# A decoder layer on eight cores: x loaded in two queues, w_qkv in two transfers, the bias lines after the turning of x, and GpSimd's extra work inside the attention

## The chip, the cores and the metric

The kernel runs as one program on the 8 cores of one Trainium2 chip. The time is the device time in microseconds of the slowest core. Engines are called as the profile calls them: PE (TensorE matmuls, PEld its weight loads), DVE (VectorE), ACT (ScalarE), POOL (GpSimd), SP (SyncE, which here only issues DMAs). ACTq, SPq and so on are the instruction queues of those engines; DMAs are issued from SP and from ACT.

## The reference

One decoder layer on x (4 batch entries, 512 rows, 256 channels), float32 throughout:

```
h  = layernorm(x)
x  = x + softmax(q k^T / 4 + bias(k - q)) v @ w_proj^T + b_proj      # 16 heads of 16 channels
x  = x + mLSTM(layernorm(x), ctx, ctx)                               # 4 heads of 64, gates from x and ctx
f  = layernorm(x)
x  = x + block(f)       # one-head attention over 256 channels, then 8 experts 256 -> 1024 -> 256,
                        # all of them, weighted by a softmax of 8 gates
```

`q, k, v = h @ w_qkv^T`. `bias` is a relative position bias: a table of 32 buckets x 16 heads, looked up by the bucket of the distance, so that for one head it depends on k - q alone.

## The kernel before

**Split.** Two cores share one batch entry. Both compute the first attention and the mLSTM part for all 512 rows; from the last block on each handles its 256 rows. Rows lie on partitions in 4 tiles of 128 (`TT = 4`). The first attention ends some 90 us into the span, and the experts (`mixing_part`) fill the rest; the change is in `attention_part` alone.

**Order.** There is no scheduler: each engine has its own program, written out by hand in `sync`, `gpsimd`, `scalar`, `tensor` and `vector`, and runs it strictly in order. They meet on semaphores (`wait_ge`, `then_inc`). A wait therefore holds back all that stands behind it on that engine.

**The start.** SP issues the four x tiles (L226), then w_qkv (L227), waits for w_qkv (L228), then issues w_proj and b_row (L230) and ctxT, gate_raw and gate_row (`load_first`, L809 to L811). ACT issues the bias table and `onehot` (L343, L344): `onehot` holds, for each of the 32 buckets, which of 1024 distances fall in it. DVE takes row statistics of each x tile (`statistics`, L622 to L625), ACT makes 1/std for two tiles at a time (`rstd_of`, L299 to L301), and DVE normalises (`normalise`, L630). PE transposes the normalised tiles (`turn_x`, L396) and ACT and DVE copy them out in a rounded high part and a low part (`copy_xT` L306, L697), since products are made as high x high + low x high + high x low in the fp32r form. Likewise POOL rounds w_qkv in four pieces (L267; pieces 0 to 2 hold the q and k columns, piece 3 the v columns) and DVE makes the low parts (`weights_low`, L691).

**The bias lines.** ACT rounds `onehot` (L349). PE multiplies the table with it (`bias_lines`, L411): 16 heads x 1024 distances. ACT copies that to SBUF (L354) and stores it in DRAM (`scratch_bias`, L357). Once the store has landed, SP loads a `strip` per head from there (`load_strip`, L237): row p of a strip is the line shifted by p, so that a window of 512 of its columns is the bias of one tile of queries. Eight strips are held; the later eight wait for units to be done with the earlier ones. Behind the strips SP issues all that the mixing part needs first (`load_second`).

**Products and stacks.** PE makes q and k in four blocks (`qk_products`, L427). ACT reads the high half (`high_half`, L310), DVE the low half (`low_half`, L635). `stack_rows` (L466) spreads each head's 16 rows by a selection matrix that POOL has built (`select`, L268 to L273), and ACT and DVE copy the results (`copy_stacks`, L370 and L705). In between PE makes the values (`v_products`, L439).

**Units.** The attention runs over 64 units (head, tile of 128 queries), heads in pairs. A unit u goes: PE score product (L479) -> DVE adds the strip and takes the row maximum (L650, signals `maxed`) -> POOL makes row_max minus the scores (L291, signals `shifted`) -> PE transposes (L502) -> ACT exponentiates two units at once (L336) -> PE multiplies with the values, in bursts of 16 products (L514) in the steps 22, 24, 38, 40, 54 and 56. PE works on the scores of unit s and the transposes of unit s - 4 in step s. DVE does units 0 and 1 ahead of its last stack copies, and PE waits for those copies before the scores of units 2 and 3.

**POOL before the units.** After its casts, constants and the clearing of q_apart and k_pad, POOL adds the projection's bias row to x (L280, four tiles, first needed at the end of the attention) and copies ctx into k_pad in two halves (L286, needed in the mLSTM part).

**Keeping PE awake.** `keep_warm(count)` (L403) multiplies two constants `count` times to fill time in which PE would stand: 8 before the bias lines, 2 after the turning.

## Time and profile before

| what | value |
|---|---|
| runs of the kernel | 259.56 us median of 2 (259.19 to 259.92) |
| profiled execution, its own time | 247.52 us |
| span of its slowest core (core 2) | 245.8 us |
| spans of all cores | 243.6 to 245.8 us |
| PE busy | 234.5 us, 95% of the span |
| DVE busy | 178.3 us, 73% |
| ACT busy | 164.8 us, 67% |
| POOL busy | 75.0 us, 30% |
| chain that ended last, by engine | PE 81%, DVE 8%, ACT 4%, issue 3%, DMA 2% |
| DMA | 29.07 MB, mean 118 GB/s |

The span is the time from the first to the last instruction on one core; the execution's own time adds 1.7 us around it. The times of rows further down count from the start of the span. A busy share is an average over stages with quite different limits. The DMA times "to landing" run from the issue by the engine to the semaphore that says the data is there.

### The profile page before, as it was taken

What the parts mean: (1) busy time and instruction counts of PE and PEld (TensorE: products, weight loads), DVE (VectorE), ACT (ScalarE), POOL (GpSimd) and SP (SyncE); (2) the same over time, 40 slices, a digit from 0 to 9 for tenths busy, and PEclk for the clock granted to TensorE, in tenths of its full rate; (3) what the DMA queues carried; (4) which work ended last, traced back from release to release, by engine and by line L of the source; (5) the groups of instructions that cost most, each with busy time, mean ns of one, the idle gap of its engine ahead of it and who ended that gap; (6) DMA issues with size and microseconds to landing.
All of it is one profiled execution on the core that took longest, in us unless ns stands there. A gap on an engine that the chain in (4) does not pass through costs nothing.

```text
span 245.8 us, 4780 instructions; the slowest of 8 cores (243.6 to 245.8 us)
## 1 busy us (share of the span) xinstructions
PE 234.5 (95%) x1718; PEld 197.6 (80%) x1718; DVE 178.3 (73%) x450; ACT 164.8 (67%) x331; POOL 75.0 (30%) x134
## 2 busy tenths in 40 slices
PE   6899899999999999999998989999999999999995
PEld 5566686676675859668897578999999999999994
DVE  1668896686684639788987765888787888888642
ACT  2646696695773714764434137979999999999761
POOL 6399998486675500033435000000000000000000
PEclk9999999999999999999997999999999999999999
DMA  5599755447600299910000092028283774000001
GB/s 106 186 209 269 228 156 167 131 137 181 147 4 0 72 331 293 285 45 3 4 0 0 0 253 91 1 99 247 85 259 128 216 163 180 3 0 4 0 0 45
DMA packets 9287, 29.07 MB, mean 118 GB/s; under 512 B 3960, under 2 KB 5376, under 8 KB 8240
## 3 DMA queue, kind: packets, MB, share of 16 engines
q1 hardware_dynamic: 9136, 28.56, 40.7%
q8 instruction: 14, 0.23, 0.4%
q10 hardware_dynamic: 128, 0.20, 0.3%
q14 instruction: 9, 0.07, 0.1%
HBM read 28.43 MB, written 0.33 MB: 117 GB/s over the span
## 4 chain that ended last, share of the span: by engine, by line
PE 81%; DVE 8%; ACT 4%; issue 3%; DMA 2%; DVEq 0%; POOL 0%; ACTq 0%
PE ps L1363 19%; PE ps L1378 18%; PE ps L502 10%; PE ps L479 5%; PE ps L514 5%; PE ps L427 2%; PE ps L1198 2%; DMA biased<-in_onehot 2%; PE ps L1225 2%; PE ps L1300 2%; PE ps L1343 2%; PE ps L542 2%; PE ps L533 1%; PE ps L439 1%; PE ps L1168 1%
## 5 line engine op out<-in xcount | busy, mean ns | idle before, releaser
L1363 PE MATMUL ps<-x_half,w_half 128*128 128x256 f32 x384 | 56.0, 283 | 0.5 <-ACT x_half L1129 0.5
L650 DVE CUSTOM_DVE_ANT_0 biased<-ps,strip 128x512 f32<-128x512 f32 x64 | 41.6, 688 | 16.3 <-PE ps L479 15.8
L1363 PEld LDWEIGHTS ps<-x_half,w_half 128*128 128x128 f32 x384 | 49.8, 188 | 0.7 <-ACT x_half L1129 0.7
L1378 PE MATMUL ps<-w_half,h_hi 128*128 128x256 f32 x256 | 48.4, 282 | 0.0
L291 POOL TENSOR_SCALAR biased<-biased,row_max 128x512 f32<-128x512 f32 x64 | 43.4, 695 | 16.0 <-DVE row_max L650 15.8
L1484 DVE TENSOR_TENSOR w_half<-w_raw,w_half 128x512 fp32r<-128x512 f32 x64 | 43.7, 688 | 0.9
L336 ACT ACTIVATE probs<-ps 128x1024 f32<-128x1024 f32 x32 | 32.3, 1025 | 17.7 <-PE ps L502 17.4
L1632 DVE TENSOR_TENSOR h_lo<-ctxT,h_hi 128x256 fp32r<-128x256 f32 x64 | 27.2, 424 | 19.5 <-ACT h_hi L1142 18.5
L1378 PEld LDWEIGHTS ps<-w_half,h_hi 128*128 128x128 f32 x256 | 39.2, 188 | 0.6 <-issue 0.3
L502 PEld LDWEIGHTS ps<-flip,biased 128*128 128x128 f32 x256 | 29.3, 141 | 10.6 <-POOL biased L291 6.3
L1139 ACT ACTIVATE ctxT<-ps,bias 128x256 f32<-128x256 f32 x64 | 30.5, 477 | 8.6 <-PE ps L1363 5.6
L1378 PE MATMUL ps<-w_half,h_lo 128*128 128x256 f32 x128 | 36.0, 281 | 0.0
L1152 ACT ACTIVATE w_half<-w_raw 128x512 fp32r<-128x512 f32 x56 | 35.5, 633 | 0.0
L502 PE MATMUL ps<-flip,biased 128*128 128x128 f32 x256 | 34.5, 275 | 0.5 <-ACT probs L336 0.5
L1142 ACT ACTIVATE h_hi<-ps,bias 128x256 fp32r<-128x256 f32 x64 | 30.1, 470 | 0.0
L1378 PEld LDWEIGHTS ps<-w_half,h_lo 128*128 128x128 f32 x128 | 24.2, 189 | 0.0
L479 PE MATMUL ps<-k_stack,q_apart 128*128 128x512 f32 x56 | 20.0, 438 | 0.4 <-DVE row_max L650 0.4
L991 POOL TENSOR_SCALAR_AFFINE_SELECT area<-area 128x128 f32<-128x128 f32 x16 | 4.8, 309 | 23.0 <-ACT area L1042 22.8
L514 PE MATMUL ps<-probs,values 128*32 128x512 f32 x96 | 11.5, 598 | 0.0
L1198 PE MATMUL ps<-m_xnT,k_pad 128*128 128x512 f32 (+3 forms) x32 | 10.0, 441 | 0.1
L1225 PEld LDWEIGHTS ps<-lin_v,area 128*128 128x128 f32 x80 | 9.4, 192 | 0.2
L1225 PE MATMUL ps<-lin_v,area 128*128 128x65 f32 x80 | 9.3, 273 | 0.0
(225 smaller groups left out, 311.3 us busy)
## 6 DMA issues: line engine op xcount, KB each, us to landing
w_raw<-in_w_exp SPq DMA_DIRECT2D x8, 2048.0 KB, 10.7
strip<-scratch_bias SPq DMA_DIRECT2D x16, 448.0 KB, 6.4
w_qkv<-in_w_qkv_t SPq DMA_DIRECT2D x1, 768.0 KB, 7.1
w_ffn<-in_w_ffn SPq DMA_DIRECT2D x1, 768.0 KB, 6.6
x_in<-in_x SPq DMA_DIRECT2D x4, 128.0 KB, 4.0
ctxT<-in_ctx_cols SPq DMA_DIRECT2D x1, 512.0 KB, 7.9
lin_v<-in_ctx_in SPq DMA_DIRECT2D x4, 128.0 KB, 3.8
w_key<-in_w_key SPq DMA_DIRECT2D x1, 257.0 KB
```

Of the source, the lines that this page charges most:

```text
L291: pool.tensor_scalar(biased[:, u % RING, :], biased[:, u % RING, :], -1.0, row_max[:, u % RING:u % RING + 1], ALU.mult, ALU.add).then_inc( ...
L336: act.activation(probs[:, h % PROB_HEADS:h % PROB_HEADS + 2, :, t * P:(t + 1) * P], ps[:, bank:bank + 2, :].rearrange("p a (k q) -> p a k ...
L479: pe.matmul(ps[:, SCORE_BANKS[u % len(SCORE_BANKS)], :], q_stack[rows_of, p, mine] if p == 0 else q_apart[:, p % 2, a, mine], k_stack[rows ...
L502: mm = pe.transpose(ps[:, TURN_BANKS[u % 4], k * P:(k + 1) * P], biased[:, u % RING, k * P:(k + 1) * P], flip[:])
L650: dve.tensor_tensor_reduce(out=biased[:, step % RING, :], in0=ps[:, SCORE_BANKS[step % len(SCORE_BANKS)], :], in1=strip[:, h % STRIPS, at: ...
L1139: act.activation(hidden[:, n % HR, :], ps[:, n % ZR, 0:OWN], ACT.Relu, bias=bias).then_inc(hid_done, 1)
L1142: act.activation(h_hi[:, n % HR, :], ps[:, n % ZR, 0:OWN], ACT.Relu, bias=bias).then_inc(hi_done, 1)
L1152: act.activation(w_half[:, e % 2, 0, i, at], w_raw[:, e % RAW, i, at], ACT.Copy).then_inc(w_hi_done, 1)
L1363: mm = pe.matmul(ps[:, n % ZR, 0:OWN], w_half[:, e % 2, wh, 0, c * HID + k * P:c * HID + (k + 1) * P], x_half[:, xh, c, :], start=(i == 0 ...
L1378: mm = pe.matmul(ps[:, 4 + 2 * (e % 2) + i, 0:CH], rhs[:, n % HR, i * P:(i + 1) * P], w_half[:, e % 2, wh, 1, k * CH:(k + 1) * CH], start= ...
L1484: dve.tensor_tensor(w_half[:, e % 2, 1, i, at], w_raw[:, e % RAW, i, at], w_half[:, e % 2, 0, i, at].bitcast(F32), ALU.subtract).then_inc( ...
L1632: dve.tensor_tensor(h_lo[:, n % HR, :], hidden[:, n % HR, :], h_hi[:, n % HR, :].bitcast(F32), ALU.subtract).then_inc(lo_done, 1)
```

## The change

- **x:** SP issues tiles 0 and 2, ACT tiles 1 and 3; ACT's order is x tile 1, table, x tile 3, `onehot`.
- **w_qkv:** the columns of q and k come in one transfer (`qk_loaded`), those of v in a second (`wv_loaded`). POOL waits for the second only before its fourth cast; SP's next loads wait for it.
- **Bias lines:** PE makes them after `turn_x`. ACT rounds `onehot` after both `rstd_of`, and copies xT before it copies and stores the bias rows.
- **Keeping PE awake:** 10 products ahead of `turn_x`, none after.
- **POOL:** x + b is added tile by tile behind the shifts of units 21, 37, 53 and 55, and k_pad is copied in halves behind those of units 23 and 39.

```diff
--- before.py
+++ after.py
@@ -157,7 +157,7 @@
         onehot_r = qk_half[0:BUCKETS, 3]
 
         table_loaded, onehot_loaded, onehot_rounded = signal("table_loaded"), signal("onehot_loaded"), signal("onehot_rounded")
-        qkv_loaded, setup_loads = signal("qkv_loaded"), signal("setup_loads")
+        qk_loaded, wv_loaded, setup_loads = signal("qk_loaded"), signal("wv_loaded"), signal("setup_loads")
         setup_pool = signal("setup_pool")
         table_split = signal("table_split")
         bias_ps = signal("bias_ps")
@@ -201,6 +201,7 @@
         ot_step = {first + GROUP * TT * g + (OT_AT if g == LAST - 1 else OT_LATE): g for g in range(LAST)}
         out_copy_step = {first + GROUP * TT * g + AV_AT + TT: g for g in range(LAST)}
         ATT_T_STEP = UNITS
+        PAD_UNITS, BIAS_UNITS = (23, 39), (21, 37, 53, 55)
         FOLLOW = 2
         END = UNITS + T_LAG
         assert max(ot_step) + FOLLOW < UNITS
@@ -210,7 +211,7 @@
         STACK_BANKS = ((0, 1, 2, 7), (0, 1, 2, 7), (2, 7, 3, 4), (2, 7, 3, 4))
         Q_HIGH, Q_LOW, K_HIGH, K_LOW = range(4)
         HIGH_BLOCKS, LOW_BLOCKS = (slice(0, 2), slice(1, 3)), (slice(2, 3), slice(0, 1))
-        WARM_UP = 8
+        WARM_UP = 10
 
         def projected(m):
 
@@ -222,10 +223,11 @@
             return (q_stack, k_stack)[b % 2][:, 4 * (b // 2):4 * (b // 2) + 4, :]
 
         def sync(sp):
-            for t in range(TT):
+            for t in range(0, TT, 2):
                 sp.dma_start(x_in[:, t, :], x[t * P:(t + 1) * P, :]).then_inc(x_loaded[t], 16)
-            sp.dma_start(w_qkv[:], w_qkv_t.rearrange("(c p) n -> p c n", p=P)).then_inc(qkv_loaded, 16)
-            sp.wait_ge(qkv_loaded, 16)
+            for loaded, mine in ((qk_loaded, slice(0, 2 * CH)), (wv_loaded, slice(2 * CH, 3 * CH))):
+                sp.dma_start(w_qkv[:, :, mine], w_qkv_t[:, mine].rearrange("(c p) n -> p c n", p=P)).then_inc(loaded, 16)
+            sp.wait_ge(wv_loaded, 16)
             for to, of in ((w_proj[:], w_proj_t.rearrange("(c p) n -> p c n", p=P)), (b_row[:], b_proj)):
                 sp.dma_start(to, of).then_inc(setup_loads, 16)
             s.load_first(sp)
@@ -262,8 +264,10 @@
                 pool.affine_select(out=rows_of_head[:], in_=rows_of_head[:], compare_op=ALU.not_equal, fill=1.0, base=-2 * HD * j,
                                    pattern=[[-HD, 2], [-1, HD]], channel_multiplier=1).then_inc(picks_done, 1)
             pool.wait_ge(ln_out, TT)
-            pool.wait_ge(qkv_loaded, 16)
+            pool.wait_ge(qk_loaded, 16)
             for n in range(4):
+                if n == 3:
+                    pool.wait_ge(wv_loaded, 16)
                 pool.tensor_copy(qkv_piece(qkv_half[0], n), qkv_piece(w_qkv, n)).then_inc(qkv_high, 1)
             pool.memset(select[:].bitcast(F32), 0.0).then_inc(select_zero, 1)
             pool.wait_ge(select_zero, 1)
@@ -274,23 +278,30 @@
                                  rows_of_head[:].unsqueeze(2).to_broadcast([P, 2, count, HD])).then_inc(select_done, 1)
             pool.memset(q_apart[:].bitcast(F32), 0.0).then_inc(apart_zero, 1)
             s.constants(pool)
-            pool.wait_ge(setup_loads, 16 * 2)
-            for t in range(TT):
+
+            def add_bias(t):
+                pool.wait_ge(setup_loads, 16 * 2)
                 pool.wait_ge(x_loaded[t], 16)
                 pool.tensor_tensor(x2[:, t, :], x_in[:, t, :], b_row[:], ALU.add).then_inc(s.x_biased, 1)
-            pool.wait_ge(s.k_pad_zero, 1)
-            pool.wait_ge(s.ctx_loaded, 16)
-            pool.wait_ge(s.x_biased, TT)
-            for parity in range(2):
+
+            def pad_k(parity):
+                pool.wait_ge(s.k_pad_zero, 1)
+                pool.wait_ge(s.ctx_loaded, 16)
                 rows_of = slice(XD * parity, XD * parity + XD)
+                pool.wait_ge(shifted, PAD_UNITS[parity] + 1)
                 pool.tensor_copy(s.k_pad[rows_of, parity::2, :], s.ctxT[rows_of, :, :]).then_inc(s.k_pad_done, 1)
-            pool.wait_ge(s.k_pad_done, 2)
+                pool.wait_ge(s.k_pad_done, parity + 1)
+
             for u in range(UNITS):
 
                 pool.wait_ge(s.maxed, u + 1)
                 pool.tensor_scalar(biased[:, u % RING, :], biased[:, u % RING, :], -1.0,
                                    row_max[:, u % RING:u % RING + 1],
                                    ALU.mult, ALU.add).then_inc(shifted, 1)
+                if u in PAD_UNITS:
+                    pad_k(PAD_UNITS.index(u))
+                if u in BIAS_UNITS:
+                    add_bias(BIAS_UNITS.index(u))
 
         def scalar(act):
             def rstd_of(half):
@@ -340,22 +351,24 @@
                     if t >= 2 and h + 4 < HEADS:
                         set_apart(h // 2 + 2, t - 2)
 
+            act.dma_start(x_in[:, 1, :], x[P:2 * P, :]).then_inc(x_loaded[1], 16)
             act.dma_start(biased[0:BUCKETS, 0, 0:HEADS], rel_table).then_inc(table_loaded, 16)
+            act.dma_start(x_in[:, 3, :], x[3 * P:4 * P, :]).then_inc(x_loaded[3], 16)
             act.dma_start(biased[0:BUCKETS, 1:3, :], onehot).then_inc(onehot_loaded, 16)
             act.preload_act_table_set("natural_log_exp_and_others")
             act.wait_ge(table_loaded, 16)
             act.activation(table_half[0], biased[0:BUCKETS, 0, 0:HEADS], ACT.Copy).then_inc(table_split, 1)
-            act.wait_ge(onehot_loaded, 16)
-            act.activation(onehot_r, biased[0:BUCKETS, 1:3, :], ACT.Copy).then_inc(onehot_rounded, 1)
             act.wait_ge(setup_pool, 5)
             rstd_of(0)
             rstd_of(1)
+            act.wait_ge(onehot_loaded, 16)
+            act.activation(onehot_r, biased[0:BUCKETS, 1:3, :], ACT.Copy).then_inc(onehot_rounded, 1)
+            copy_xT()
             act.wait_ge(bias_ps, 2)
             act.activation(bias_rows[0:HEADS, :].rearrange("p (a n) -> p a n", a=2), ps[0:HEADS, 0:2, :], ACT.Copy) \
                 .then_inc(bias_line, 1)
             act.wait_ge(bias_line, 1)
             act.dma_start(bias_dram.ap(), bias_rows[0:HEADS, :]).then_inc(bias_stored, 16)
-            copy_xT()
 
             def copy_values(i):
                 act.wait_ge(v_ps, i + 1)
@@ -588,10 +601,8 @@
 
             pe.wait_ge(setup_pool, 4)
             keep_warm(WARM_UP)
+            turn_x()
             bias_lines()
-            turn_x()
-            keep_warm(2)
-            pe.wait_ge(qkv_loaded, 16)
             qk_products(0)
             qk_products(1)
             pe.wait_ge(bias_line, 1)
```

## Rows read from the trace of the kernel before

**Rows 1.** the chain of waits of core 2, 0 to 60 us: start, duration, what

```profile
1.24 4.75 DMA biased<-in_onehot
...
6.01 1.06 ACT qk_half L349
...
7.12 1.88 PE ps L411 x4
...
10.90 0.85 PE ps L403 x4
```

**Rows 2.** timeline of core 2: start, duration, engine, line, tile, [idle before, what ended it]

```profile
7.19 0.43 DVE L622 BATCH_NORM_STATS2 stats<-x_in 128x6 f32<-128x256 f32 x1 [0.25 <-DMA x_in<-in_x]
...
9.86 2.05 POOL L267 CAST qkv_high<-w_qkv 128x256 fp32r<-128x256 f32 x4 [4.44 <-DMA w_qkv<-in_w_qkv_t]
...
10.08 0.35 ACTq L357 DMA_DIRECT2D scratch_bias<-bias_rows  x1
...
14.37 0.60 ACT L310 ACTIVATE qk_half<-ps 128x512 fp32r<-128x512 f32 x1 [2.35 <-PE ps L427]
...
23.30 0.68 DVE L650 CUSTOM_DVE_ANT_0 biased<-ps,strip 128x512 f32<-128x512 f32 x1
...
25.88 0.20 PEld L479 LDWEIGHTS ps<-k_stack,q_stack 64*128 64x128 f32 x2
```

**Rows 3.** timeline of core 5, up to its first unit

```profile
7.86 1.33 PE L396 MATMUL ps<-ident,xn 128*128 128x128 f32 x8
...
10.19 2.05 POOL L267 CAST qkv_high<-w_qkv 128x256 fp32r<-128x256 f32 x4 [4.77 <-DMA w_qkv<-in_w_qkv_t]
...
13.24 0.60 ACT L310 ACTIVATE qk_half<-ps 128x512 fp32r<-128x512 f32 x1 [2.78 <-PE ps L427]
...
22.18 0.68 DVE L650 CUSTOM_DVE_ANT_0 biased<-ps,strip 128x512 f32<-128x512 f32 x1
```

**Rows 4.** spans and mean granted clock of three of the eight cores

```profile
core 2: 245.8 us, clock 0.993
...
core 5: 243.6 us, clock 1.000
...
core 7: 245.5 us, clock 0.992
```

**Rows 5.** core 2, one stretch: busy time of each engine, clock, DMA share, GB/s

```profile
7.00:8.00 1.00, 0.88 (x3) 0.31 (x4) 0.81 (x4) 0.63 (x4) 0.00 (x0) 1.00 1.03 347
```

**Rows 6.** DMA issues, KB, us to landing: cores 3 (four rows), 5, 2, 2

```profile
15.38 5.42 SPq L237 DMA_DIRECT2D strip<-scratch_bias  x8
...
strip<-scratch_bias SPq DMA_DIRECT2D x1, 448.0 KB, 7.2
...
strip<-scratch_bias SPq DMA_DIRECT2D x1, 448.0 KB, 8.0
...
scratch_bias<-bias_rows ACTq DMA_DIRECT2D x1, 64.0 KB, 5.1
...
scratch_bias<-bias_rows ACTq DMA_DIRECT2D x1, 64.0 KB, 1.9
...
scratch_bias<-bias_rows ACTq DMA_DIRECT2D x1, 64.0 KB, 4.0
...
strip<-scratch_bias SPq DMA_DIRECT2D x1, 448.0 KB, 5.8
```

**Rows 7.** timeline of core 7, around its second unit

```profile
23.26 0.69 DVE L650 CUSTOM_DVE_ANT_0 biased<-ps,strip 128x512 f32<-128x512 f32 x1 [0.40 <-DMA strip<-scratch_bias]
...
25.26 0.50 PE L479 MATMUL ps<-k_stack,q_stack 64*128 64x512 f32 x2 [1.02 <-issue]
```

**Rows 8.** timeline of core 2, engine POOL

```profile
20.13 2.82 POOL L280 TENSOR_TENSOR x<-x_in,b_row 128x256 f32<-128x256 f32 x4
...
23.12 2.13 POOL L286 COPY k_pad<-ctxT 64x1024 f32<-64x1024 f32 x2 [0.17 <-POOL x L280]
...
44.15 2.71 POOL L291 TENSOR_SCALAR biased<-biased,row_max 128x512 f32<-128x512 f32 x4 [1.97 <-DVE row_max L650]
```

## The prediction

> **What bounds the kernel now.** The first page says that PE is busy 95% of the span, so any gain has to come from the start, from a wait of PE, or from work taken off PE. The change touches nothing after the attention. I read the chain that ended last, from the start: on core 2, the slowest, it runs from the landing of `onehot` over its rounding on ACT, the four bias products and the turning of x into the products of q and k [rows 1], and from there PE holds it nearly without a break. Four dependent stages therefore stand ahead of the first useful product: `onehot` lands at 5.99 (1.24 + 4.75), rounding ends at 7.07, the bias lines at 9.00, the turning at 10.90. The timeline of core 2 shows the rest: the last x tile is taken up at 7.19, w_qkv at 9.86, the bias rows go to DRAM at 10.08, the first q half is read at 14.37, and the first unit of the attention starts on DVE at 23.30, the second some 0.7 later, at 24.0; products for units 2 and 3 start at 25.88 [rows 2].
>
> Does a shift of the start reach the end? Core 5, whose `onehot` landed earlier, starts its first unit at 22.18 [rows 3], 1.1 before core 2, and its span is 2.2 shorter [rows 4]. So a gain ahead of the attention comes through in full, about one for one; what decides is whether it gets through to the first units.
>
> **The change, part by part.**
>
> *x in two queues.* SP issues two x tiles and ACT two, so the last is issued one issue earlier, and `onehot`, before second on ACT's queue, is fourth. Landing of the last tile: bound 0.0 earlier (the bytes ahead of it are the same but for `onehot`) and 1.2 earlier (the difference between its take-up at 7.19 and the landing of `onehot` at 5.99, which with the same bytes ahead of it came in a queue of its own) [rows 1, 2]. I take 0.4, nearer to the lower bound, since the last tile still has the other three ahead of it on the same engines. ACT pays two more issues ahead of its table load; that load hides under the wait for x. By the Trainium skill, page "DMA: Bandwidth & Descriptors", section "Issuing engines are not separate DMA queues", loads issued from several engines run on the same 16 DMA engines and only the issuing time is saved; by it the gain here is that issuing time and no more.
>
> *Turning.* With x ready it no longer waits for the bias products. Core 5, where they were early, ended its turning at 9.19 (7.86 + 1.33) [rows 3]; less 0.4 that is 8.8, against 10.90 on core 2. ACT rounds `onehot` (1.06) in the meantime if it has landed by about 7.7; then it copies xT until about 9.9.
>
> *w_qkv in two transfers.* The q and k columns are 512 of 768 KB. In the last stretch that load ran at 347 GB/s [rows 5], so they are in 256/347 = 0.74 earlier: cast from 9.1 instead of 9.86. Bounds: 0 (shorter rows cost what the smaller size gives) and 0.74; I take the latter, as nothing else stands in that queue. The one more issue on SP lies under the wait for x. SP's next loads and POOL's fourth cast wait for the value columns, so for the same last byte: no change; behind that cast stand the `select` tiles, which stay on time.
>
> *First products.* Core 5 was bound by w_qkv, not by the turning: from its first cast (10.19) to the first q half (13.24) it took 3.05 [rows 3]. So after: 9.1 + 3.05 = 12.15. That is at core 5's PE speed. If PE runs as on core 2, the bias products take 1.88 from 8.8, to 10.7, and from there 14.37 - 10.90 - 0.85 (the warm-up products that the change takes away there [rows 1]) = 2.62, so 13.3. The gain at this point is 1.1 to 2.2. As both cores need 8.93 from the first q half to the first unit (23.30 - 14.37, 22.18 - 13.24) [rows 2, 3], DVE asks for strip 0 at 21.1 to 22.2, for strip 1 at 21.8 to 22.9.
>
> *Bias lines behind the turning.* This is the price. Products end between 9.9 and 10.7, ACT's copy and issue take 1.08 (10.08 - 9.00): the store is issued between 11.05 and 11.8, I take 11.3, which is 1.2 later than on core 2. Its flight: 1.9 on core 5, where w_qkv was still in flight and SP's next loads were not issued; 4.0 on core 2, which issued it 0.2 after w_qkv had landed; 5.1 on core 3, issued at 10.3 in the midst of those loads [rows 3, 6]. Afterwards it is behind all of them, nearest to core 3, and I take 4.0 to 5.1: SP may issue the strips at 15.3 to 16.4. Strip 0 landed 5.8 after its issue on core 2 and 7.2 on core 3; strip 1 8.0 after its own issue on core 3, which came about 0.4 after SP's first at 15.38, thus 8.4 in all [rows 6], and for core 2 I add the same 1.2, 7.0. Strip 1 therefore comes between 22.3 and 24.8, in the middle 23.5. That is 0.6 to 1.7 after DVE asks for it. On core 7 this wait is there already: the second unit starts at 23.26 after 0.40 of waiting for its strip, and PE then stands 1.02 before units 2 and 3 at 25.26 [rows 7]. Queued behind the waiting unit on DVE are the last stack copies, and PE waits for those: 25.26 - 23.26 = 2.0. So after: 23.5 + 2.0 = 25.5 against 25.88, a gain of 0.4. Core 7's stand costs a little more: from 25.26 to its end 220.2, on core 2 219.9 [rows 2, 4, 7]; so 0.3 back.
>
> *POOL.* x + b (2.82) and k_pad (2.13) leave the stretch before unit 0 [rows 8]; they ended at 25.25, and PE takes up the first shifted unit only after the products of units 2 and 3, which start at 25.88 [rows 2], so by itself this is worth 0, and it keeps POOL from being late if the units come 2.0 earlier. Inside the attention POOL stood 1.97 before unit 24 [rows 8], that is from 42.18, when units 22 and 23 were done; 0.71 (one x + b) and 1.07 (one k_pad half) added after 21 and 23 end at 43.96, before unit 24 is there at 44.15. That row repeats behind units 39 and 55; ahead of the latter only two x + b (1.41) are added. Cost 0; if the cover is gone, at most the 1.8 of one group, the time of one x + b and one k_pad half.
>
> Sum on core 2: -0.4 + 0.3, with other cores that were earlier losing more but not up to its end: -0.1 to -0.3, I take **-0.2**. The profiled execution took 247.52 (span 245.8 and 1.7 around it), so 247.3. The two runs shown have 259.56 in the middle, 12.04 above; no row of the trace says what they had more, and the change does not touch the difference. I forecast timed runs, so 259.56 - 0.2 = 259.3 or rounded so, but the same program has been seen at both levels, and which one the next runs have is open.
>
> **Rivals.**
> (A) The forecast: upstream gain of 1.1 to 2.2 eaten by the wait for strips 0 and 1. For it: core 7's wait, and strips that landed between 19.8 and 22.6 on cores 2 and 3.
> (B) The strips are in time: the store goes as on core 5 (11.05 + 1.9 = 12.95) or the strips as on core 2. Then the whole 2.2 comes through: 245.3 (257.4 at the timed level). For it: the store is on ACT's queue, not behind ctxT on SP's. The Trainium skill, the same page, section "Queues, rings and completion order", has each DMA engine take turns between its queues; by it the store would not wait for the loads before it, and that is this rival. Core 3's 5.1 speaks against.
> (C) Slower: the store is late at every step (11.8 + 5.1 = 16.9) and strip 1 lands 8.4 on, at 25.3. From 24.0 on this decides; the second unit is 1.3 late, and PE's stand costs 0.3: 249.1 (261.2). For it: the move is 1.2 with certainty, and core 3's figures. Against: the later the strips, the less of SP's earlier loads is left beside them, as core 2's 5.8 shows, its first strip having been issued at 14.1 (10.08 + 4.0).
> (D) Two queues do not bring x earlier, and `onehot` in fourth place lands near 8.7: copying of xT waits for the rounding, which takes the gain of x; w_qkv still bounds the products, so only the store moves, by 0.5: 247.8 (259.8).
>
> **How the numbers follow.** A 0.45, B 0.27, C 0.18, D 0.10. The range takes in B's -2.2 and C's +1.6 with 0.3 for what the slowest of eight adds: 245.0 to 249.4 at the profiled level, 257.1 to 261.4 at the timed one. As both levels have been seen, the range reaches over both: 245.0 to 261.4, the forecast's own being 258.6 to 260.4. Two per cent, about what a measurement of this kernel tells from no change, is 5 us; no case reaches it, faster or slower. I leave 0.08 for faster by more and 0.04 for slower, for levels that differ and for what the trace does not show; within 2% 0.88.
>
> **What would show it.** Right: turning over by 8.8 and ahead of the bias products; first q half before 13.3; store issued at 11.05 to 11.8; SP's first strip after 15; DVE's first or second unit with an idle time that a strip ended; POOL's additions ending before the next row_max. Wrong: no strip wait on the slowest core (B), first scores of units 2 and 3 past 25.9 (C), rounding of `onehot` that ends after the turning (D), or PE waiting for POOL at units 22 to 28. A span more than 3 us from 245.8 would mean that a step outside this list moved.

## The result, and the profile after

The changed kernel takes **262.39 us**, the median of 14 executions (250.26 to 263.41); beside it, on the same chip, the kernel before took 259.03 in 11 (247.80 to 274.61). Both medians stand about 12 us above the spans read below because in most executions two or four cores ran at a lower granted clock, so executions and cores without it are compared throughout. Those took 250.26 to 250.95 against 247.80 and 248.04. Ratio: **1.0105, 95% interval 1.0077 to 1.0133**. The change costs about 2.6 us; the forecast was a gain of 0.2, and a range up to 261.4 (249.4 at the level of the profile); the times lie above it at either level. It is slower by less than 2%, but the interval lies wholly above 1.

The profiled execution took 262.36. The spans of its cores, with the mean granted clock of TensorE:

```profile
core 0: 247.5 us, clock 0.986
...
core 2: 248.0 us, clock 0.978
...
core 4: 260.6 us, clock 0.912
core 5: 260.4 us, clock 0.899
...
core 7: 246.7 us, clock 0.985
```

The six cores other than 4 and 5 end at 246.7 to 248.0, against 243.7 to 245.8 for the same six before. I read core 2, the one that the prediction was worked out on: 245.8 before, 248.0 after. The timeline of its start (start, duration, engine, line; in brackets the idle time before it and what ended that):

```profile
1.71 0.94 SPq L229 DMA_DIRECT2D w_qkv<-in_w_qkv_t  x2
1.72 0.45 ACTq L356 DMA_DIRECT2D x_in<-in_x  x1
...
8.95 0.43 DVE L633 BATCH_NORM_STATS2 stats<-x_in 128x6 f32<-128x256 f32 x1 [3.71 <-DMA x_in<-in_x]
...
9.94 1.97 PE L409 MATMUL ps<-ident,xn 128*128 128x128 f32 x8 [3.96 <-DVE xn L641]
...
10.99 2.05 POOL L271 CAST qkv_high<-w_qkv 128x256 fp32r<-128x256 f32 x4 [5.57 <-DVE xn L641]
...
11.84 1.88 PE L424 MATMUL ps<-qk_half 32*16 32x512 f32 x4
...
14.68 1.05 PE L440 MATMUL ps<-xT_half_high,qkv_low 128*128 128x512 f32 x2
...
14.81 0.34 ACTq L371 DMA_DIRECT2D scratch_bias<-bias_rows  x1
...
16.62 0.60 ACT L321 ACTIVATE qk_half<-ps 128x512 fp32r<-128x512 f32 x1 [1.84 <-PE ps L440]
...
18.15 4.85 SPq L239 DMA_DIRECT2D strip<-scratch_bias  x8
...
26.57 0.68 DVE L661 CUSTOM_DVE_ANT_0 biased<-ps,strip 128x512 f32<-128x512 f32 x1
...
29.15 0.20 PEld L492 LDWEIGHTS ps<-k_stack,q_stack 64*128 64x128 f32 x2
```

Read it against the rows of before. The last x tile is taken up at 8.95 instead of 7.19 [rows 2], after 3.71 us in which DVE had nothing. PE stands 3.96 before the turning. The first q half is read at 16.62 instead of 14.37, the first unit starts at 26.57 instead of 23.30, without a wait for a strip, and the products for units 2 and 3 at 29.15 instead of 25.88 [rows 2]: 3.3 late. Of these, 1.0 is there when the turning ends (11.91 against 10.90). Another 1.0 comes from the bias products, which now stand between the turning and the first product, where 0.85 of warm-up products stood: that product starts at 13.66, and at 11.67 before. The last 1.3 comes on the way from there to the first unit. The span grew by 2.2 only, because before, core 2 ran at a granted clock of 0.83 for 10 us around 135, which it did not do after: from the products for units 2 and 3 to the end it took 219.9 before and 218.8 after. Cores 0, 1, 3, 6 and 7 show the same: units 2 and 3 start at 24.51 to 25.91 before, and at 27.91 to 28.61 after.

The chain that ended last names the tile. Core 2 (start, duration, what):

```profile
1.72 7.21 DMA x_in<-in_x
...
9.94 1.97 PE ps L409 x8
11.91 1.81 PE ps L424 x4
13.73 5.34 PE ps L440 x12
```

`onehot` and the bias lines have gone from the head of the chain, as the change wants it. A transfer of one x tile, 7.21 us long, has come in their place. The DMA issues of core 2 between 1.6 and 1.9 us, with the size and the time to landing:

```profile
w_qkv<-in_w_qkv_t SPq DMA_DIRECT2D x1, 512.0 KB, 7.8
...
x_in<-in_x ACTq DMA_DIRECT2D x1, 128.0 KB, 7.2
```

The tiles issued earlier took 3.1 to 3.3. The last one is issued 0.01 after w_qkv's q and k columns, and lands 0.6 before them.

PE's rate is part of the loss as well. Windows of core 2 (length; busy time of PE, PEld, DVE, ACT and POOL, with the number of instructions; granted clock, DMA share, GB/s):

```profile
0.00:6.00 6.00, 4.01 (x20) 3.82 (x20) 1.27 (x6) 2.00 (x4) 3.95 (x16) 1.00 0.50 113
6.00:10.00 4.00, 0.06 (x1) 0.06 (x1) 1.05 (x5) 0.34 (x2) 0.00 (x0) 0.82 0.63 192
10.00:19.00 9.00, 9.00 (x28) 5.69 (x28) 4.50 (x9) 3.80 (x6) 7.95 (x15) 0.51 0.47 112
```

The last of these windows in the kernel before:

```profile
10.00:19.00 9.00, 8.64 (x43) 6.09 (x41) 6.17 (x11) 4.02 (x8) 8.94 (x18) 1.00 0.92 207
```

PE does nothing from 6 to 10, and is granted 0.51, that is the lower of its two levels (1.2 of 2.4 GHz), from 10 to 19, though it is busy throughout: 28 instructions, where the kernel before ran 43 in the same window at 1.00. One product pair takes 1.05 and the next starts 0.85 later; after 19 us the same pair takes 0.62. The eight turnings took 1.97 (1.33 on core 5 before [rows 3]). Core 2 was no stranger to this rate before: there too the turning took 1.97, and the full rate was back only near 13.9, as the last section shows. What is new is that it lasts until 19.

### The profile page after: what moved, and what is told of

Read it like the earlier page. It is cut to its first block, busy times and chain, and to the rows that moved or that the text cites. A ratio compares the mean times of both kernels' runs of the same rounds, so it can differ in the third digit from the quotient of the medians.

```text
span 260.6 us, 4786 instructions; the slowest of 8 cores (246.7 to 260.6 us)
## 1 busy us (share of the span) xinstructions
PE 247.9 (95%) x1718; PEld 209.9 (81%) x1718; DVE 178.4 (68%) x450; ACT 165.3 (63%) x331; POOL 74.9 (29%) x134
## 4 chain that ended last, share of the span: by engine, by line
PE 83%; DVE 7%; ACT 3%; DMA 3%; issue 3%; ACTq 0%; POOL 0%; DVEq 0%
PE ps L1374 20%; PE ps L1389 20%; PE ps L515 10%; PE ps L492 5%; PE ps L527 4%; DMA x_in<-in_x 3%; PE ps L440 2%; PE ps L1209 2%; PE ps L1236 2%; PE ps L1354 2%; PE ps L1331 2%; PE ps L1311 1%; PE ps L555 1%; PE ps L546 1%; PE ps L452 1%
## 5 line engine op out<-in xcount | busy, mean ns | idle before, releaser
L1374 PE MATMUL ps<-x_half,w_half 128*128 128x256 f32 x384 | 62.1, 304 | 0.5 <-ACT x_half L1140 0.5
L1374 PEld LDWEIGHTS ps<-x_half,w_half 128*128 128x128 f32 x384 | 56.6, 220 | 0.7 <-ACT x_half L1140 0.7
L1389 PE MATMUL ps<-w_half,h_hi 128*128 128x256 f32 x256 | 53.9, 305 | 0.0
L1389 PEld LDWEIGHTS ps<-w_half,h_hi 128*128 128x128 f32 x256 | 45.1, 219 | 0.5 <-issue 0.4
L1389 PE MATMUL ps<-w_half,h_lo 128*128 128x256 f32 x128 | 38.8, 303 | 0.0
L1389 PEld LDWEIGHTS ps<-w_half,h_lo 128*128 128x128 f32 x128 | 28.0, 219 | 0.0
L527 PE MATMUL ps<-probs,values 128*32 128x512 f32 x96 | 11.5, 598 | 0.0
```

The source lines that it names most:

```text
L1374: mm = pe.matmul(ps[:, n % ZR, 0:OWN], w_half[:, e % 2, wh, 0, c * HID + k * P:c * HID + (k + 1) * P], x_half[:, xh, c, :], start=(i == 0 ...
L1389: mm = pe.matmul(ps[:, 4 + 2 * (e % 2) + i, 0:CH], rhs[:, n % HR, i * P:(i + 1) * P], w_half[:, e % 2, wh, 1, k * CH:(k + 1) * CH], start= ...
```

## The experiments

Ratios are to the kernel before, executed on the same chip. Where I say "store", it is the bias lines' way to DRAM, and "strips" are what SP loads back from it.

**1. x in two queues alone.** The kernel before, with SP and ACT issuing two tiles each in the change's order, all else as before.

```diff
-            for t in range(TT):
+            for t in range(0, TT, 2):
                 sp.dma_start(x_in[:, t, :], x[t * P:(t + 1) * P, :]).then_inc(x_loaded[t], 16)
...
+            act.dma_start(x_in[:, 1, :], x[P:2 * P, :]).then_inc(x_loaded[1], 16)
             act.dma_start(biased[0:BUCKETS, 0, 0:HEADS], rel_table).then_inc(table_loaded, 16)
+            act.dma_start(x_in[:, 3, :], x[3 * P:4 * P, :]).then_inc(x_loaded[3], 16)
             act.dma_start(biased[0:BUCKETS, 1:3, :], onehot).then_inc(onehot_loaded, 16)
```

> The kernel before with x in two queues and nothing else; w_qkv stays one transfer, but SP now issues it at about 1.7 us, next to x tile 3 on ACT's queue, where before it stood behind all of x at 2.65. Theory S (x tile 3 and w_qkv share the same DMA engines, so the tile ends with w_qkv): the last x tile is taken up at 8.3 to 9.0, against 7.19 before, and the units start 1 to 2 us later than before; time +1 to +2 us. Theory P (the split of w_qkv into shorter rows is what slows everything): the last tile comes by 7.2 or earlier and the time is that of before within 0.5 us.

Measured: **1.0168 (1.0141 to 1.0195)**, some 4.2 us, so this part alone loses more than the whole change, and twice what I had expected at most. Core 2, timeline:

```profile
9.05 0.43 DVE L630 BATCH_NORM_STATS2 stats<-x_in 128x6 f32<-128x256 f32 x1 [3.72 <-DMA x_in<-in_x]
...
9.55 1.06 ACT L358 ACTIVATE qk_half<-biased 32x1024 fp32r<-32x1024 f32 x1 [4.75 <-DMA biased<-in_onehot]
...
10.66 1.88 PE L420 MATMUL ps<-qk_half 32*16 32x512 f32 x4 [4.91 <-ACT qk_half L358]
...
12.47 1.97 PE L405 MATMUL ps<-ident,xn 128*128 128x128 f32 x8
```

Both of ACT's later transfers are late, the tile and `onehot`. Here ACT still rounds `onehot` ahead of the 1/std, and PE still makes the bias products ahead of the turning, so both delays add up: turning at 12.47, against 9.94 in the changed kernel. Placing the bias lines behind the turning takes part of this loss back.

**2. The change with x back on SP.** SP issues four tiles as before, ACT none.

```diff
-            for t in range(0, TT, 2):
+            for t in range(TT):
...
-            act.dma_start(x_in[:, 1, :], x[P:2 * P, :]).then_inc(x_loaded[1], 16)
...
-            act.dma_start(x_in[:, 3, :], x[3 * P:4 * P, :]).then_inc(x_loaded[3], 16)
```

> The change with x back in one queue on SP (w_qkv in two transfers, bias lines behind the turning and POOL's work inside the attention are kept). Theory S: the last tile is back at 6.6 to 7.2, the turning ends before 9.6, and the loss of 2.6 us goes; what remains is the wait for the strips, so the time is within 1 us of before and a DVE wait for a strip of 0.5 to 1.5 us shows ahead of unit 0 or 1. Theory B (the late bias lines are the loss): still 1.5 us or more slower than before.

Measured: **1.0079 (1.0046 to 1.0112)**. The last tile is back at 6.3 to 7.2 and the turning at 7.45 to 8.2, and still it is slower than before, by 2.0 us where I had expected 1 at most; only core 7 waits for a strip (0.27). PE's ten warm-up products end at 6.0 to 6.6, and it stands until the turning. Two cores, two outcomes; first core 2, window 7.9 to 14, then core 5:

```profile
7.90:14.00 6.10, 6.10 (x19) 3.41 (x20) 3.75 (x8) 3.18 (x5) 5.07 (x10) 0.59 0.58 123
```

```profile
7.90:14.00 6.10, 5.98 (x31) 3.42 (x32) 4.31 (x9) 4.01 (x7) 5.46 (x10) 1.00 0.55 122
```

Core 2 had stood 1.65 before the turning, core 5 0.84: the first was granted 0.59, the second 1.00. They got through 19 and 31 instructions in the same stretch, and have the first q half at 14.13 and 11.63. Five of eight cores made the bias products at 1.88 like core 2. The length of the stand alone does not tell which: core 6 stood 1.50 and kept the full rate (turning 1.40), core 4 stood 0.99 and did not (1.97). The five have units 2 and 3 at 26.5 to 26.8, after all that the kernel before has (24.5 to 26.0). So the bias lines behind the turning have a cost of their own: in the kernel before they gave PE work while x was on its way. The profiled execution took 248.20, the least of the five behind the ratio, and shows 0.7 of the 2.0 us; where the others lose more is not shown.

**3. The change, w_qkv issued after the last x tile has landed.**

```diff
+            sp.wait_ge(x_loaded[TT - 1], 16)
             for loaded, mine in ((qk_loaded, slice(0, 2 * CH)), (wv_loaded, slice(2 * CH, 3 * CH))):
```

> The change, but SP issues w_qkv only once x tile 3 has landed. Theory S: with no w_qkv in flight the last x tile lands before 6.5, the turning ends near 8.5, and w_qkv's q and k columns land late, near 11 or 12, which is then the bound; time about that of the change or up to 1 us more. Theory Q (ACT's queue itself is slow, by the small rows of the table ahead of the tile): the last tile still lands after 8.

Measured: **1.0031 (1.0013 to 1.005)**. Core 2, timeline:

```profile
1.71 0.45 ACTq L357 DMA_DIRECT2D x_in<-in_x  x1
...
5.26 0.90 SPq L230 DMA_DIRECT2D w_qkv<-in_w_qkv_t  x2
5.27 0.43 DVE L634 BATCH_NORM_STATS2 stats<-x_in 128x6 f32<-128x256 f32 x1 [0.50 <-DMA x_in<-in_x]
...
6.27 1.48 PE L410 MATMUL ps<-ident,xn 128*128 128x128 f32 x8 [0.37 <-DVE xn L642]
...
9.17 2.06 POOL L272 CAST qkv_high<-w_qkv 128x256 fp32r<-128x256 f32 x4 [3.74 <-DMA w_qkv<-in_w_qkv_t]
```

The tile is issued at the same 1.71, in the same place of the same queue; only the neighbour is gone, and it is there at 5.27 instead of 8.95 (5.27 to 6.28 on all cores). Neither ACT's queue nor the tile's place in it makes the delay, but w_qkv in flight. PE stands only 0.37 before the turning, and makes the bias products in 1.09. Most of the loss is gone (1.0031 against 1.0105), while I had expected the time of the change or more. Although w_qkv is asked for 3.5 us later, the cast starts at 9.17 to 11.36, on five of the eight cores earlier than in the changed kernel (10.31 to 10.99): there it waited for the layer norm, not for its weights.

**4. The change with 23 warm-up products instead of 10,** which fills PE's idle time and touches no transfer.

```diff
-        WARM_UP = 10
+        WARM_UP = 23
```

> The change with 23 warm-up products in place of 10, so that PE is busy until x is there. Theory C (part of the loss is PE running at half its rate from the turning to the second product block, since it stood 4 us): the pairs of line 440 take 0.62 to 0.75 from the first on instead of 1.05 and 1.22, the first scores of units 2 and 3 come 1 to 2.5 us earlier than in the change (29.2 on core 2), and the time falls by as much unless strips then bound it. Theory N (PE's rate does not matter there, as the landing of x and w_qkv does): less than 0.5 us.

Measured: **1.0163 (1.0135 to 1.0191)**, slower than the change, although the start is faster. Core 2, windows:

```profile
6.00:10.00 4.00, 4.00 (x28) 4.00 (x28) 1.98 (x7) 1.41 (x3) 0.38 (x2) 1.00 0.44 131
10.00:19.00 9.00, 8.63 (x51) 5.34 (x50) 6.54 (x11) 5.36 (x10) 8.87 (x20) 1.00 0.70 177
```

51 instructions from 10 to 19 us instead of 28, at 1.00 instead of 0.51; the first q half is at 13.4 to 14.4 on all cores instead of 15.5 to 16.6, with the x tile as late as ever (7.6 to 9.15). So the lower level cost 2.1 to 2.2 us of the start. Five cores end at 243.8 to 245.2, where the kernel before has 243.6 to 245.8: on these the late tile, with PE at the full rate, is no loss against it. The slowest, core 7, has 250.2: its first unit waits 0.81 for a strip and its second 2.57, from a store issued at 13.01. The gain of PE is real, and the strips take it back on three cores (1, 5 and 7; core 3 waits 0.36), which decides the time of all eight.

**5. Warm-up products on top of experiment 2** (16, where PE stood there): x early, PE never idle, bias lines behind the turning.

```diff
-        WARM_UP = 10
+        WARM_UP = 16
```

> The change with x back in one queue and 16 warm-up products, so that neither x nor PE's rate holds the start. Theory of the prediction (late bias lines make the strips late once the rest is quick): first q half at 11.6 to 12.5, DVE asks for strip 0 near 20.6, SP's first strip issued at 15 to 16.6, and several cores wait 0.5 to 2.5 us for strips; time at or above before. Rival: strips come within 6 us and all cores go as cores 5 and 6 of the run with x back (unit 0 at 20.6 to 21.2, no wait), time 1.5 to 2.5 us below before.

Measured: **1.01 (1.0059 to 1.0141)**. The first q half is read at 11.8 to 12.4 on all cores (14.37 and 13.24 on cores 2 and 5 before), and the whole is slower than the kernel before. Timeline of core 5, span 248.5:

```profile
11.38 0.32 ACTq L369 DMA_DIRECT2D scratch_bias<-bias_rows  x1
16.46 4.76 SPq L239 DMA_DIRECT2D strip<-scratch_bias  x8
...
22.29 0.69 DVE L659 CUSTOM_DVE_ANT_0 biased<-ps,strip 128x512 f32<-128x512 f32 x1 [1.22 <-DMA strip<-scratch_bias]
...
25.33 0.69 DVE L659 CUSTOM_DVE_ANT_0 biased<-ps,strip 128x512 f32<-128x512 f32 x1 [2.35 <-DMA strip<-scratch_bias]
...
27.34 0.80 PE L490 MATMUL ps<-k_stack,q_stack 64*128 64x512 f32 x2 [3.70 <-issue]
```

This is the price of the prediction's step on the bias lines, laid bare: the store is issued at 11.38 (I had 11.3), flies 5.1 (4.0 to 5.1), the first strip is issued at 16.46 (15.3 to 16.4), and the second unit starts at 25.33 (strip 1 at 22.3 to 24.8; rival C had 25.3). PE stands 3.70, and is granted 0.82 to 0.83 in the 20 us around and after it. Cores 0, 3 and 5 end at 247.7 to 248.5 this way, cores 4 and 6, with no strip wait, at 242.6 and 242.2. The three have the latest first strips (issued at 15.92 to 16.46), but core 4 issued its own at 15.81 and waits for none: 0.1 to 0.7 of issue does not make waits of 2.2 to 3.6, and what else does no view shows.

**6. The bias lines behind the turning alone,** on the kernel before: ACT and PE in the change's order, x on SP, w_qkv in one transfer, POOL ahead of the units, 8 warm-up products.

```diff
             keep_warm(WARM_UP)
-            bias_lines()
             turn_x()
-            keep_warm(2)
+            bias_lines()
```

> The kernel before with nothing but the bias lines (and ACT's rounding and store) behind the turning; 8 warm-up products, w_qkv in one transfer, POOL as before. If the move by itself costs, it is by PE standing from 5.75 to the turning at about 8 (then the first product pairs take 1.05 and more) and by SP's first strip after 15: time +1 to +2 us. If it is harmless: turning over by 9.6, first q half by 13.3, time -1 to 0.

It has no ratio. In the profiled execution (261.3) cores 2 to 5 have spans of 245.1 to 246.6, bias products of 1.79 to 1.88, the store at 11.6 to 13.2, the first strip at 16.2 to 16.9, and the products for units 2 and 3 at 26.0 to 27.8, against 24.8 to 26.0 on the same cores before. That looks like experiment 2; how much time it costs is not shown.

**7. w_qkv in two transfers, POOL inside the attention, 13 warm-up products, and nothing else of the change:** x on SP, the bias lines ahead of the turning. It ran twice; POOL's lines are those of the change.

```diff
-        WARM_UP = 8
+        WARM_UP = 13
...
-            sp.dma_start(w_qkv[:], w_qkv_t.rearrange("(c p) n -> p c n", p=P)).then_inc(qkv_loaded, 16)
+            for loaded, mine in ((qk_loaded, slice(0, 2 * CH)), (wv_loaded, slice(2 * CH, 3 * CH))):
+                sp.dma_start(w_qkv[:, :, mine], w_qkv_t[:, mine].rearrange("(c p) n -> p c n", p=P)).then_inc(loaded, 16)
```

> The kernel before with three parts of the change: w_qkv in two transfers, POOL's x + b and k_pad inside the attention, and 13 warm-up products ahead of the bias lines (8 before); x stays in one queue and the bias lines stay ahead of the turning. Theory S + C (the two queues and the standing PE are what the change loses by; an early store keeps the strips in time): the last x tile at 6.6 to 7.2, bias products in 1.08 rather than 1.88, first q half by 13.0 on all cores, units of 2 and 3 by 25.0, time 0.5 to 1.5 us below before. Theory W (the split of w_qkv costs by its shorter rows): q and k columns no earlier than 9.5, time of before or slower.

> The same kernel as in the run best1, for its interval: 1 to 1.6 us below before (ratio 0.993 to 0.996), by first scores of units 2 and 3 at 23.5 to 24.7 on all cores instead of 24.5 to 26.

The first time gave 246.06, with 247.31 to 249.29 before beside it. The second: **0.996 (0.9926 to 0.9993)**, from six executions of 245.55 to 248.60 against fourteen of 246.11 to 248.15. A seventh, of 249.74, is not in the ratio; its slowest core has 248.0 at a mean clock of 0.979, and with it the plain means of the two kernels are 0.1% apart. Spans of 242.6 to 243.5 and 245.0 on core 7. Timeline of core 2:

```profile
6.82 1.09 PE L422 MATMUL ps<-qk_half 32*16 32x512 f32 x4
...
7.84 1.23 PE L407 MATMUL ps<-ident,xn 128*128 128x128 f32 x8
...
8.64 2.05 POOL L271 CAST qkv_high<-w_qkv 128x256 fp32r<-128x256 f32 x4 [3.22 <-DVE xn L640]
...
8.99 0.32 ACTq L368 DMA_DIRECT2D scratch_bias<-bias_rows  x1
```

The bias products take 1.09, not 1.88 [rows 1], the turning 1.23, the store leaves at 8.99, and the cast starts at 8.64 (8.5 to 9.0 on the cores), on core 2 no longer bound by w_qkv but by the layer norm. This beats the changed kernel (1.0105) clearly. Against the kernel before it is at best a gain of 0.4%: the interval ends just under 1, and with the execution that is not in the ratio it would most likely take in 1.

**8. The same with POOL's work ahead of the units again.**

```diff
+            for t in range(TT):
+                add_bias(t)
+            for parity in range(2):
+                pad_k(parity)
             for u in range(UNITS):
...
-                if u in PAD_UNITS:
-                    pad_k(PAD_UNITS.index(u))
-                if u in BIAS_UNITS:
-                    add_bias(BIAS_UNITS.index(u))
```

> best1 with POOL's x + b and k_pad back ahead of unit 0. If POOL ahead of the units is covered (the prediction's cost and gain of 0), the time is that of best1 within 0.3 us. Rival: with the units 1 to 1.5 us earlier, POOL, free only near 24.8, hands over unit 0 at 25.5 where PE wants it near 26.0: still covered, but less than 0.5 us is left; if the casts or loads are later than that on some core, up to 0.7 us is lost.

Measured: 1.0013 (0.997 to 1.0056), spans 242.4 to 243.7, and from units 2 and 3 to the end 218.8 to 220.1, where experiment 7 has 218.8 to 220.5. The two ratios are 0.5% apart and their intervals overlap, so what POOL's move gives is not resolved.

**9. The order of ACT's transfers.** The change, with both x tiles issued ahead of the table.

```diff
             act.dma_start(x_in[:, 1, :], x[P:2 * P, :]).then_inc(x_loaded[1], 16)
-            act.dma_start(biased[0:BUCKETS, 0, 0:HEADS], rel_table).then_inc(table_loaded, 16)
             act.dma_start(x_in[:, 3, :], x[3 * P:4 * P, :]).then_inc(x_loaded[3], 16)
+            act.dma_start(biased[0:BUCKETS, 0, 0:HEADS], rel_table).then_inc(table_loaded, 16)
```

> The change with ACT's order x tile 1, x tile 3, table, onehot, so that tile 3 is issued at 1.24, before w_qkv at 1.7, and no longer next to it. Theory S1 (what counts is whether w_qkv's packets are ahead of or among the tile's): the last tile lands by 6.0, PE stands 1 to 2 us less, first q half at 13.5 to 15, time 1 to 2 us below the change. Theory S2 (the tile ends only as the engines' whole load ends, whatever the order): it still lands after 8, and the time is that of the change.

Measured: one execution of 249.8, spans 246.0 to 248.0: no clear gain on the change. On core 2 the tiles land 2.8 to 3.0 after their issue (2.7 to 4.1 on all cores), as expected; now the table stands beside w_qkv. DMA issues of core 2, 1.6 to 1.9 us, and what waits for it, of the timeline:

```profile
w_qkv<-in_w_qkv_t SPq DMA_DIRECT2D x1, 512.0 KB, 7.6
...
biased<-in_rel_table ACTq DMA_DIRECT2D x1, 2.0 KB, 5.6
```

```profile
7.38 0.21 ACT L360 ACTIVATE qk_half<-biased 32x16 fp32r<-32x16 f32 x1 [3.42 <-DMA biased<-in_rel_table]
...
7.63 0.16 DVE L695 TENSOR_TENSOR qk_half<-biased,qk_half 32x16 fp32r<-32x16 f32 x1 [2.91 <-ACT qk_half L360]
7.72 0.41 DVE L633 BATCH_NORM_STATS2 stats<-x_in 128x6 f32<-128x256 f32 x1
```

Two kilobytes take 5.6 us, where they took 3.0 one issue earlier and 2.1 in the kernel before. DVE's split of the table stands in its queue ahead of the last tile's statistics, so the tile, long there, waits. My expectation of the time missed that another transfer takes the late place.

**10. Experiment 7 with x in two queues in that order.**

```diff
-            for t in range(TT):
+            for t in range(0, TT, 2):
...
+            act.dma_start(x_in[:, 1, :], x[P:2 * P, :]).then_inc(x_loaded[1], 16)
+            act.dma_start(x_in[:, 3, :], x[3 * P:4 * P, :]).then_inc(x_loaded[3], 16)
```

> best1 with x in two queues in that same order (ACT: x tile 1, tile 3, table, onehot). Theory S1: last tile by 6.0 instead of 6.9, but onehot, fourth behind them, lands with w_qkv at 7.5 to 9 and now gates the bias products, which stand ahead of the turning: the start is no earlier than best1's, 0 to +2 us. Were onehot to land by 5.5 as well, 0.5 us below best1.

Measured: **1.0134 (1.0116 to 1.0151)**, 3.3 us, more than the 2 that I had allowed; `onehot`, now beside w_qkv, is rounded at 9.0 to 9.6, and the turning behind the bias products comes at 11.5 to 12.5.

**11. and 12. w_qkv issued once tile 0 has landed** (at 3.2 to 3.9 us, when ACT's four transfers are all issued): in the change, and in experiment 7 with x in two queues.

```diff
+            sp.wait_ge(x_loaded[0], 16)
             for loaded, mine in ((qk_loaded, slice(0, 2 * CH)), (wv_loaded, slice(2 * CH, 3 * CH))):
```

> The change, but SP issues w_qkv only once x tile 0 has landed, at about 3.3 us, after all four issues of ACT. Theory O (what ACT issues beside or after w_qkv ends with w_qkv; what it issues ahead of it does not): last x tile at 4.5 to 6.3, onehot by 6.5, q and k columns near 9 to 10, bias store at 10.5 to 13, SP's first strip at 14.5 to 17; time between that of the change and that of before, 0 to 1.2 us above before. Theory L (any w_qkv in flight delays tiles not yet landed): last tile at 7.5 or later.

> best1 with x in two queues and w_qkv held until x tile 0 is there. Theory O: last x tile 0.5 to 1.5 us earlier than best1's 6.3 to 6.9, onehot near 5 to 6.5, but q and k columns at 9 to 10 instead of 8.5 to 9, so the first q half no earlier than 12 to 13: time of best1 within 0.7 us, still below or at before. Theory L: last tile after 7.5 and onehot after 8, time 1 us or more above before, as in best2.

The change so: 1.0051 (1.001 to 1.0092). The last tile is taken up at 5.8 to 6.8, cast 8.3 to 9.0, first q half 11.3 to 12.0 on seven cores, the fastest start of all. Four cores end at 242.3 to 242.6. Core 5 waits 1.97 and 2.14 for its first two strips and ends at 248.3, core 3 waits 0.91 and 1.65 and ends at 247.3. Experiment 7 so: 245.98 once, with 247.19 to 248.26 before; spans of 243.2 to 245.0 on cores 2 to 7 of the profiled execution. No interval, and no sign that it beats experiment 7.

**13. The change once more,** beside experiment 7's first run.

> The whole change again, unedited, beside the other kernels on the same chip: last x tile at 8.3 to 9.0, PE standing about 4 us before the turning, pairs of line 440 at 1.05 us, first scores of units 2 and 3 at 28 to 29.2, ratio to before 1.008 to 1.013.

Measured: 1.0072 (0.9993 to 1.0151), from executions of 250.1 and 250.2 against six of 247.31 to 249.29; last tile 8.1 to 9.4, spans 246.9 to 248.5. Trace and times are as the first time; by itself this ratio does not quite rule out that there is no difference.

**Put together.** Ratios to the kernel before; all four have w_qkv in two transfers and POOL inside. The warm-up products differ (13 and 2 in the upper row, 10 in the lower), and so does ACT's order in the two kernels on the right.

| | x on SP | x in two queues |
|---|---|---|
| bias lines ahead of the turning | 0.996 (exp. 7) | 1.0134 (exp. 10) |
| bias lines behind it | 1.0079 (exp. 2) | 1.0105 (the change) |

Either part alone turns what is at best a gain of 0.4% into a loss, and the two do not add. In both, PE stands and then runs at the lower level, so they share a part of their cost; that this is all of the overlap is not shown. The bias lines behind the turning do not lose by PE's stand alone: experiment 5 takes the stand away and is at 1.01 still, by the strips.

## Why the prediction was wrong

The time lies above the range and the sign was missed. At units 2 and 3 the sum had a gain of 0.4 (25.5 against 25.88); the products came 3.3 late. The premise that a shift of the start reaches the end held, and better than the rows that it was read from: core 5, 1.1 ahead of core 2 at the first unit, ended 2.2 earlier, of which 1.1 was core 2's stretch at 0.83 (its lag behind core 5 is 1.1 up to 127 us and 2.2 from 136 on). Step by step:

**x in two queues: the step that failed first.** The tile was to land 0.4 earlier, with bounds of 0.0 and 1.2; on core 2 it came 1.76 later (7.19 to 8.95). I counted the bytes ahead of the last tile and left out what is issued beside it. With x in one queue, w_qkv was behind all four tiles in the same queue. With two queues SP has only two tiles to issue, so w_qkv's issue moves from 2.65 (x on SP, experiments 2 and 7) to 1.71, and beside it stands ACT's third transfer. Experiment 3 shows that this neighbour is the cause. A later tile was outside my bounds without a reason given for leaving it out.

The page of the Trainium skill that I drew on, "DMA: Bandwidth & Descriptors", has in its section "Queues, rings and completion order" the rule that bears on it: a completion is a write that lands only after every earlier write of its DMA engine, across that engine's queues. By it a small transfer issued beside a large one reports when part of the large one is through. The traces agree in kind: the 128 KB tile took 7.2 and the 2 KB table 5.6 beside w_qkv, 3.3 and 3.0 when issued ahead of it. Which of w_qkv's writes were ahead of them in each engine no view shows, so that this rule is the reason is not shown; that w_qkv in flight is, experiment 3 shows. I had used the same section for engines that take turns between queues, as a reason that a store might be quick, and not for what a load beside w_qkv must wait for.

**Turning by 8.8:** 11.91, and past 8.8 on every core. From the tile's landing to the turning the working was right (8.95 to 9.94 is one tile's statistics and normalisation). It did come ahead of the bias products.

**w_qkv in two transfers:** cast forecast at 9.1, found at 10.99. The columns had landed at 9.5 (1.71 + 7.8), the cast waited for the layer norm. With x on SP and PE kept busy it came at 8.64 (experiment 7), so the direction of this step was right where it could work. There it gave 1.2 against 9.86 [rows 2], more than the bound of 0.74, and the cast waited for the layer norm even so.

**First q half at 12.15 to 13.3:** 16.62. Beside the late start the term of PE's rate was mis-sized. I took core 5's or core 2's speed of before and did not price what PE's stand before the turning would do. In my own rows core 2 had the bias products at 1.88 and took 1.90 for the turning (9.00 to 10.90), core 5 took 1.33; the place to ask why was there. Experiment 4 measures what the lower level cost the start of the changed kernel: 2.1 to 2.2 us.

**Store and strips:** the store was to leave at 11.05 to 11.8 and left at 14.81, as it stands behind all of the above. Its mechanism, late strips that eat what is gained upstream, did not act on core 2 of the changed kernel (a wait of 0.65 on core 0, of 0.23 on core 5, and none on the others): DVE asked for its strips late too. Experiment 5 shows that it is right and how large: once the start is as quick as I had forecast it and a little quicker (11.8 to 12.4), the store and the strips come at the late end of what I gave, strip 1 at rival C's 25.3, the waits are 1.22 and 2.35 instead of 0.6 to 1.7, and the whole takes 250.3 (C: 249.1). Its price was mis-sized as well. I took 0.3 for a stand like core 7's, from 220.2 against core 2's 219.9; that 219.9 held the stretch at 0.83 told above. Against the 218.8 of a core without one, the stand costs 1.4: core 7 was granted 0.72 from 28 to 32 us, and lags behind core 5 by 0.5 at units 2 and 3 and by 2.0 at the end of the attention.

**POOL at nothing:** right, as far as the runs resolve it. Core 2, POOL's rows at 44 us:

```profile
44.08 0.75 POOL L285 TENSOR_TENSOR x<-x_in,b_row 128x256 f32<-128x256 f32 x1
...
46.34 1.03 POOL L292 COPY k_pad<-ctxT 64x1024 f32<-64x1024 f32 x1 [0.17 <-POOL biased L298]
...
52.13 2.06 POOL L298 TENSOR_SCALAR biased<-biased,row_max 128x512 f32<-128x512 f32 x3 [1.91 <-DVE row_max L661]
```

POOL does the addition and the copy between its units and again stands 1.91 for DVE soon after, as before [rows 8]; weight loads wait 6.3 us for POOL in all, before and after. Experiment 8, with POOL's work ahead of the units, has 7.2 of that wait on core 2 where experiment 7 has 6.3, and no difference in time that its interval could tell.

**The rivals.** C (slower, 249.1) named the sign that was seen, units 2 and 3 past 25.9, but by a late strip; the 29.15 here has no strip in it. D had `onehot` landing near 8.7 in fourth place: it landed at about 9.4 (issued at 2.19, 7.2 in flight) and was rounded before the copying of xT, at 10.06. D saw that one of ACT's transfers would be late and not that the x tile in front of it would be. Of the signs of being wrong two spoke, those of B (no strip wait on core 2) and of C, though they stand for opposite cases. The sign for a step outside the working, a span more than 3 us from 245.8, stayed silent at 2.2, because the 3.3 us of the start met 1.1 that core 2 no longer lost; a bound on the last tile's landing would have spoken.

## What to carry to other kernels

When a load moves to another queue, ask what the first queue now issues sooner, and put every small or early-needed transfer ahead of the large one in time, over both queues, not within its own. Price an order of work on PE with the idle time that it opens as well as with the wait that it closes: what stood first may have been what kept PE going. A store that is loaded back (the bias lines here) has a chain of some 14 us behind it (11.38 to 25.33 in experiment 5), so even 1 us more at its head shows as soon as the rest gets quick, and on a few cores first.

## What the runs showed of the hardware that I had not expected

- A transfer's time depends on its neighbour more than on its size: 2 KB 5.6 us and 128 KB 7.2 us beside w_qkv, 2.1 to 3.0 and about 3.2 ahead of it.
- After 3.96 us without work TensorE was granted 0.51 for 9 us in which it was busy throughout; after 1.65 us of it 0.59 on one core, and after 0.84 on another 1.00. The length of the stand did not decide alone: of two more cores of the same execution (experiment 2) one kept the full rate after 1.50, and one did not after 0.99. The durations tell more than the clock column: in the kernel before, core 2's bias products took 1.88 and its turning 1.97 (the first in [rows 1]), as after, and the window of 8 to 14 us has 1.00 beside them. There the full rate was back near 13.9, in the changed kernel at 19. Core 2 of the kernel before, PE:

```profile
11.67 1.19 PE L427 MATMUL ps<-xT_half_high,qkv_high 128*128 128x512 f32 x2
12.67 1.05 PE L427 MATMUL ps<-xT_half_high,qkv_low 128*128 128x512 f32 x2
...
14.17 0.63 PE L427 MATMUL ps<-xT_half_high,qkv_high 128*128 128x512 f32 x2
```

- The same strips, issued within 0.7 us of each other, kept DVE waiting 0 on core 4 and 3.6 us in two waits on core 5 of the same execution (experiment 5), and this moved between cores from run to run. It stays open.
